# Window attention with two scans: values computed once per token and gathered through device memory

## What was changed

Values are computed once per token: each product takes one image row of 32 tokens as its weights, and four rows stand on the four quarters of the partitions of `v_ps`; 8 calls of 8 products each. A scratch in device memory, `v_windows`, holds for every strip 34 columns x 6 rows of keys. Four transfers per pair of strips store the drained values there (two bodies, the rows that the strips above and below share), and two transfers per strip load the 60 keys of each block. The border values (constant, as the border pixels are zero but for position and bias) are made by four products in the head and stored by eight transfers. A key's number now runs by column, so the scores are written with a stride of 6 elements, and the mask is reordered once. The windows on ScalarE go, three warming products in the head give way to the border products, and two key jobs of image 1 stand in other slots. The diff, cut (declarations and semaphores are left out):

```diff
...
-    V_ROWS, V_PAIRS = [(0, 12), (12, 24), (24, HP)], NB // 2
-    V_KEYS = KC * max(r1 - r0 for r0, r1 in V_ROWS)
-    WIN_SLOTS = [-1, 0, 3, 7, 8, 10]
-    V_SLOTS = [0, 1, 1, 2, 4, 5, 7, 8, 9, 10, 11, 12]
+    V_PAIRS = STRIPS // 2
+    V_SLOTS = [-1, 0, 2, 4, 7, 8, 10, 11]
+    V_STORES = 4
     EPS, SCALE = 1e-5, float(depth) ** -0.5
...
-             (8, "early"): ("K", 1, 1, 0), (8, "mid"): ("K", 1, 1, 1), (10, "early"): ("K", 1, 2, 0), (10, "mid"): ("K", 1, 2, 1),
-             (11, "early"): ("G2", 0)}
+             (8, "early"): ("K", 1, 1, 0), (9, "early"): ("K", 1, 1, 1), (10, "early"): ("K", 1, 2, 0),
+             (11, "early"): ("G2", 0), (11, "mid"): ("K", 1, 2, 1)}
...
-        mask = fixed_in[:, P:P + NK].unsqueeze(1).broadcast_to([P, heads, NK])
+        by_column = sb("by_column", [P, NK])
+        mask = by_column[:, :].unsqueeze(1).broadcast_to([P, heads, NK])
...
-        xw = sb("xw", [CA, 2, NB, V_KEYS])
         q_sb = sb("q_sb", [P, 2, 2, QC])
         DS = depth + 1
-        v_tok = sb("v_tok", [P, 2, NB, 2, HG, DS])
+        v_tok = sb("v_tok", [P, 2, 2, 2, HG, DS])
+        v_edge = sb("v_edge", [2 * W + HP, 2, 2, HG, DS])
+        v_windows = nc.dram_tensor("v_windows", (STRIPS, WP, KR, 2 * HG * DS), f32, kind="Internal").ap()
...
-        def value_parts(s):
-
-            i, n = divmod(s, STRIPS)
-            parts = [(len(V_ROWS) * i + g, max(r0, BR * n), min(r1, BR * n + KR)) for g, (r0, r1) in enumerate(V_ROWS)]
-            return [p for p in parts if p[1] < p[2]]
+        def stored_pairs(i, n):
+
+            return range(V_PAIRS * i + max(n - 1, 0) // 2, V_PAIRS * i + min(n + 1, STRIPS - 1) // 2 + 1)
...
         def loads_of(s):
 
-            return 16 * sum(2 * len(value_parts(n)) for n in range(s % VALUE_BUFS, s + 1, VALUE_BUFS))
...
+            return 16 * 2 * (s // VALUE_BUFS + 1)
...
+            def store_values(m):
+
+                i, t = m // V_PAIRS, 2 * (m % V_PAIRS)
+                for n in range(max(t - 1, 0), min(t + 3, STRIPS)) if i else ():
+                    sp.wait_ge(v_loaded[n % VALUE_BUFS], loads_of(n))
+                sp.wait_ge(v_ready, m + 1)
+                tokens = v_tok[:, m % 2].rearrange("k t e j d -> k t (e j d)")
+                for n in range(2):
+                    sp.dma_start(v_windows[t + n, 1:1 + W, 1:1 + BR, :].rearrange("c r n -> r c n"), tokens[:, n]).then_inc(v_stored[m % 2], 16)
+                above, below = slice(max(t - 1, 0), t + 1), slice(t + 1, min(t + 3, STRIPS))
+                sp.dma_start(v_windows[above, 1:1 + W, KR - 1, :].rearrange("n c x -> c n x"), tokens[0:W, above.start + 1 - t:2]).then_inc(v_stored[m % 2], 16)
+                sp.dma_start(v_windows[below, 1:1 + W, 0, :].rearrange("n c x -> c n x"), tokens[P - W:P, 0:below.stop - t - 1]).then_inc(v_stored[m % 2], 16)
+
+            edge = v_edge[:, :].rearrange("k t e j d -> k t (e j d)")
+
+            def store_edges():
+
+                for column, k0, side in ((0, 2 * W, 0), (WP - 1, 0, 1)):
+                    sp.wait_ge(edge_ready, side + 1)
+                    if side == 0:
+                        sp.dma_start(v_windows[0, 1:1 + W, 0, :], edge[0:W, 0]).then_inc(edges_stored, 16)
+                    sp.dma_start(v_windows[:, column, 1:1 + BR, :], edge[k0 + 1:k0 + 1 + H, side]).then_inc(edges_stored, 16)
+                    sp.dma_start(v_windows[:, column, 0, :], edge[k0:k0 + H:BR, side]).then_inc(edges_stored, 16)
+                    sp.dma_start(v_windows[:, column, KR - 1, :], edge[k0 + BR + 1:k0 + HP:BR, side]).then_inc(edges_stored, 16)
+
             def load_values(s):
 
+                i, n = divmod(s, STRIPS)
                 after(sp, pv_done, s - VALUE_BUFS + 1)
-                for g, r0, r1 in value_parts(s):
-                    sp.wait_ge(v_ready, V_PAIRS * (g + 1))
-                    n, first = divmod(s, STRIPS)[1], V_ROWS[g % len(V_ROWS)][0]
-                    dst, src = KC * (r0 - BR * n), KC * (r0 - first)
-                    for e in range(2):
-                        sp.dma_start(v_sb[KPAD * e + dst:KPAD * e + dst + KC * (r1 - r0), s % VALUE_BUFS, :, e].rearrange("k b j d -> k b (j d)"),
-                                     v_tok[src:src + KC * (r1 - r0), g % 2, :, e].rearrange("k b j d -> k b (j d)")).then_inc(v_loaded[s % VALUE_BUFS], 16)
-
+                sp.wait_ge(edges_stored, 16 * 7)
+                if n == STRIPS - 1:
+                    sp.wait_ge(last_edge_stored, 16)
+                for m in stored_pairs(i, n):
+                    sp.wait_ge(v_stored[m % 2], 16 * V_STORES * (m // 2 + 1))
+                first = v_windows[n, 0:1, 0:1, 0:1]
+                for e in range(2):
+                    keys = bass.AP(tensor=first.tensor, offset=first.offset + HG * DS * e, ap=[[2 * HG * DS, NK], [BC * KR * 2 * HG * DS, NB], [1, HG * DS]])
+                    sp.dma_start(v_sb[KPAD * e:KPAD * e + NK, s % VALUE_BUFS, :, e].rearrange("k b j d -> k b (j d)"), keys).then_inc(v_loaded[s % VALUE_BUFS], 16)
+
+            sp.wait_ge(ones_made, 2)
+            store_edges()
+            store_values(0)
             sp.wait_ge(values_zeroed, 1)
-            sp.wait_ge(ones_made, 1)
             for s in range(SLOTS):
+                if s == 2:
+                    sp.dma_start(v_windows[STRIPS - 1, 1:1 + W, KR - 1, :], edge[W:2 * W, 0]).then_inc(last_edge_stored, 16)
+                for m in range(1, len(V_SLOTS)):
+                    if s == min(n for n in range(SLOTS) if m in stored_pairs(*divmod(n, STRIPS))):
+                        store_values(m)
                 load_values(s)
...
-                            dst = by_head(dst)[:, :, 0:NK].rearrange("p h (r w) -> p h r w", w=KC)
+                            dst = by_head(dst)[:, :, 0:NK].rearrange("p h (w r) -> p h r w", r=KR)
...
+            def values_of(tokens, k0, t):
+                k1 = k0 + tokens.shape[1]
+                dst = v_ps[k0:k1, heads * depth * t:heads * depth * (t + 1)].rearrange("k (e j d) -> k e j d", e=2, d=depth)
+                return nc.tensor.matmul(dst, tokens, wv.rearrange("c (j e d) -> c e j d", e=2, d=depth), start=True, stop=True)
+
+            def edge_values():
+
+                values_of(xp_img[0][:, 0, 1:1 + W], 0, 0)
+                values_of(xp_img[0][:, HP - 1, 1:1 + W], W, 0)
+                values_of(xp_img[0][:, :, 0], 2 * W, 0)
+                values_of(xp_img[0][:, :, WP - 1], 0, 1).then_inc(edge_done, 1)
+
             def values(m):
-                g, pair = divmod(m, V_PAIRS)
-                i, part = divmod(g, len(V_ROWS))
-                r0, r1 = V_ROWS[part]
+                i, t = m // V_PAIRS, 2 * (m % V_PAIRS)
                 after(pe, v_ready, m)
-                pe.wait_ge(win_ready, g + 1)
-                for t in range(2):
-                    dst = v_ps[0:KC * (r1 - r0), heads * depth * t:heads * depth * (t + 1)].rearrange("k (e j d) -> k e j d", e=2, d=depth)
-                    done = nc.tensor.matmul(dst, xw[:, g % 2, 2 * pair + t, 0:KC * (r1 - r0)], wv.rearrange("c (j e d) -> c e j d", e=2, d=depth),
-                                            start=True, stop=True)
+                pe.wait_ge(edge_ready, 2)
+                pe.wait_ge(xp_ready, 2 * i + (1 if t == 0 else 2))
+                for n in range(2):
+                    for r in range(BR):
+                        done = values_of(xp_img[i][:, 1 + BR * (t + n) + r, 1:1 + W], W * r, n)
                 done.then_inc(v_done, 1)
...
-            keep_busy(2, pt_ps)
+            pe.wait_ge(weights_in, 16)
+            pe.wait_ge(pos_in[0], 16)
+            pe.wait_ge(borders_zeroed, 1)
+            edge_values()
             pe.wait_ge(drift_made, 1)
             for g in range(2):
                 done = nc.tensor.matmul(scan_ps[0:2, 0:C], wv_pos[:, g, :], wo[:, g, :], start=(g == 0), stop=(g == 1))
             done.then_inc(drift_done, 1)
-            keep_busy(1, pt_ps)
-            pe.wait_ge(weights_in, 16)
-            pe.wait_ge(pos_in[0], 16)
-            pe.wait_ge(borders_zeroed, 1)
             pe.wait_ge(xp_ready, 1)
             run_job(("K", 0, 0, 0))
             queries(0)
             run_job(("K", 0, 0, 1))
+            values(0)
             pe.wait_ge(drift_made, 2)
             nc.tensor.matmul(op_ps[0:C, 0:W + H], drift[:, :], pos[:, :], start=True, stop=True).then_inc(drift_done, 1)
...
-                for m in pairs_at(s)[:-1]:
-                    values(m)
...
                     scan_product(0, k)
                 if s + 1 < SLOTS:
                     queries(s + 1)
+                for m in pairs_at(s):
+                    values(m)
                 if s == 2:
                     pe.wait_ge(lines_made, 1)
                     weighted(0)
                 job_slot(s, "early")
                 job_slot(s, "mid")
-                for m in pairs_at(s)[-1:]:
-                    values(m)
...
-            def windows(g):
...
-                act.wait_ge(xp_ready, 2 * i + 2)
```

(52 more changed lines are left out.)

## The computation

```python
def _L0_conv_ref(x, Wq, bq, Wk, bk, Wv, bv, Wo, bo):        # x: (16, 32, 32, 96), 8 heads of 32
    kv_in = _local_window_kv(x, 3)                          # zero-padded 3 x 3 patches and their 2 offsets
    q = jnp.einsum('bxyc,chd->bxyhd', x, Wq) + bq
    k = jnp.einsum('bxykc,chd->bxykhd', kv_in, Wk) + bk
    v = jnp.einsum('bxykc,chd->bxykhd', kv_in, Wv) + bv
    attn = jax.nn.softmax(jnp.einsum('bxyhd,bxykhd->bxyhk', q, k) * scale, axis=-1)
    return jnp.einsum('bxyhd,hdc->bxyc', jnp.einsum('bxyhk,bxykhd->bxyhd', attn, v), Wo) + bo

x = x + _L0_conv_ref(_gn(x), ...)
x = x + _L1_conv_ref(_gn(x), A, Bv, Cv, Dv, res_scale)      # h = h @ A + Bv * x_t; y = Cv * h + (Dv + res) * x_t
```

## Baseline

| | |
|---|---|
| time, median of 3 runs | 114.22 us (114.05 to 114.62) |
| the profiled execution | 114.42 us, span 112.9 us on its slowest core |
| granted TensorE clock | 0.992 to 1.0 on all cores |
| TensorE busy (weight loads) | 104.6 us, 93% (85.3 us, 76%) |
| VectorE, ScalarE, GpSimd busy | 64%, 58%, 40% |
| chain of waits | 74% TensorE, 7% ScalarE, 5% VectorE, 4% issue, 4% DMA |
| transfers | 10164 packets, 6.45 MB |

### One profiled run, no edit

How to read it: one execution, slowest core, us unless ns; L and a number is a source line. 1 busy time by engine, 2 the same in 40 slices (tenths; PEclk the granted TensorE clock), 3 DMA queues, 4 the chain that set the end, 5 groups by cost and what they waited for, 6 DMA issues and landing times.

```text
span 112.9 us, 3985 instructions; the slowest of 8 cores (112.1 to 112.9 us)
## 1 busy us (share of the span) xinstructions
PE 104.6 (93%) x1613; PEld 85.3 (76%) x1613; DVE 71.9 (64%) x181; ACT 64.9 (58%) x133; POOL 44.6 (40%) x53
## 2 busy tenths in 40 slices
PE   6999999699999989999989999899988999899970
PEld 6998668578788867777867878486966888579960
DVE  0256462456579688765665759887546878966870
ACT  0071877639745645778466668837363325693951
POOL 7008779612130538321303057330323007568840
PEclk9999999999999999999999999999999999999999
DMA  2852000431530025000440143221300000000033
GB/s 49 228 126 78 0 6 0 135 111 31 142 101 10 3 70 142 4 6 0 115 110 20 29 115 110 57 62 34 90 6 0 9 3 0 0 0 9 0 139 139
DMA packets 10164, 6.45 MB, mean 57 GB/s; under 512 B 1337, under 2 KB 9913, under 8 KB 10146
## 3 DMA queue, kind: packets, MB, share of 16 engines
q1 hardware_dynamic: 10002, 6.00, 19.3%
q10 hardware_dynamic: 144, 0.20, 0.7%
HBM read 1.36 MB, written 0.79 MB: 19 GB/s over the span
## 4 chain that ended last, share of the span: by engine, by line
PE 74%; ACT 7%; DVE 5%; issue 4%; DMA 4%; DVEq 2%; SPq 1%; POOL 1%; ACTq 0%
PE v_ps L478 9%; PE qt_ps L467 9%; PE op_ps L502 8%; PE score_ps L457 6%; PE pt_ps L489 5%; PE pt_ps L615 5%; PE job_ps L547 5%; PE op_ps L526 4%; PE scan_ps L601 4%; PE score_ps L601 4%; DMA v_sb<-v_tok 4%; ACT state L792 3%; PE qt_ps L512 2%; PE qt_ps L601 2%; PE scan_ps L547 2%
## 5 line engine op out<-in xcount | busy, mean ns | idle before, releaser
L1139 POOL TENSOR_TENSOR probs<-probs,mx 128x480 f32<-128x480 f32 (+1 forms) x17 | 16.0, 944 | 45.6 <-DVE mx L906 45.6
L900 DVE TENSOR_TENSOR probs<-score_ps,fixed_in 128x480 f32<-128x480 f32 (+1 forms) x17 | 10.6, 623 | 9.4 <-PE score_ps L457 9.4
L748 ACT ACTIVATE v_tok<-v_ps 120x512 f32<-120x512 f32 (+1 forms) x12 | 7.2, 597 | 9.6 <-PE v_ps L478 8.0
L478 PE MATMUL v_ps<-weights,xw 99*120 99x256 f32 (+1 forms) x48 | 12.5, 384 | 0.1
L739 ACT ACTIVATE q_sb<-qt_ps 128x256 f32<-128x256 f32 x16 | 6.1, 384 | 11.1 <-PE qt_ps L467 11.1
L467 PE MATMUL qt_ps<-xp,weights 99*128 99x128 f32 x64 | 12.0, 310 | 0.0
L502 PE MATMUL op_ps<-v_sb,pt_sb 128*32 128x66 f32 x480 | 10.1, 223 | 1.4 <-issue 0.9
L502 PEld LDWEIGHTS op_ps<-v_sb,pt_sb 128*32 128x32 f32 x480 | 7.7, 108 | 4.7 <-issue 4.1
L906 DVE TENSOR_REDUCE mx<-probs 128x8 f32<-128x480 f32 (+1 forms) x17 | 10.6, 623 | 0.5
L734 ACT ACTIVATE probs<-probs 128x480 f32<-128x480 f32 (+1 forms) x17 | 9.8, 577 | 1.8 <-POOL probs L1139 1.8
L457 PE MATMUL score_ps<-k_bd,q_sb 64*32 64x120 f32 x512 | 10.6, 270 | 0.0
(11 more groups left out here) (138 smaller groups left out, 212.2 us busy)
## 6 DMA issues: line engine op xcount, KB each, us to landing
v_sb<-v_tok SPq DMA_DIRECT2D x24, 123.8 KB, 2.6
out<-by_token SPq DMA_DIRECT2D x4, 192.0 KB, 1.9
v_sb<-v_tok SPq DMA_DIRECT2D x8, 82.5 KB
by_token<-in_x SPq DMA_DIRECT2D x1, 384.0 KB, 4.1
v_sb<-v_tok SPq DMA_DIRECT2D x8, 41.2 KB
weights<-in_weights SPq DMA_DIRECT2D x1, 297.0 KB
by_token<-in_x ACTq DMA_DIRECT2D x1, 192.0 KB, 3.5
by_token<-in_x SPq DMA_DIRECT2D x1, 192.0 KB, 3.7
```

The costliest lines, as they stand in the source:

```text
L478: done = nc.tensor.matmul(dst, xw[:, g % 2, 2 * pair + t, 0:KC * (r1 - r0)], wv.rearrange("c (j e d) -> c e j d", e=2, d=depth), start=Tru ...
L900: nc.vector.tensor_tensor(by_bank(probs[:, s % 2, heads_of(g), 0:NK], g), scores_of(g), by_bank(mask[:, heads_of(g)], g), ALU.add)\
L1139: nc.gpsimd.tensor_tensor(scores, scores, mx[:, s % 2, heads_of(g)].unsqueeze(2).broadcast_to(list(scores.shape)), ALU.subtract)\
```

## On the chip

The edit cost 8.0% of the run time.

The changed kernel takes 123.72 us (median of 4 runs), the kernel before took 114.27 us beside it: ratio 1.080, 95% interval 1.077 to 1.083, 9.4 us slower.

What follows compares the result with a forecast made beforehand. TensorE, busy 93% of the span, was taken as the bound. Terms -3.4 +0.3 +0.4 +2.5 gave -0.2 us; a removed wait and lighter ScalarE gave back some 0.4 more: 113.6 us, range 111.0 to 118.5.

Steps and rivals of the forecast that it cites:

- TensorE bounds the slots.: All slots: TensorE, busy 93% of the span and 74% of the chain, sets the time, so removed products shorten it.
- The way of the values, +2.5 us: Head, SyncE's queue: storing and reloading values makes strip 0 about 1 us late, strip 1 near 28 us; stalls cost 2.5 us.
- the load's 2.6 us: SyncE's queue: time after which a load of four blocks lands in the kernel before; stores were given 2 to 2.5 us.
- Value products, -3.4 us: TensorE: twelve value calls making 10.3 us become eight of about 0.86 us, 6.9 us together, saving 3.4 us.
- The head, +0.3 us for border products and +0.4 us for their drains: Head: border products cost 0.3 us more than the warming ones; their two drains delay the first scores about 0.4 us.
- From slot 4 on the loads are ahead again: Slot 4 onward: loads of values arrive ahead of need again, so the stalls of about 2.5 us stay in the head.
- The way to the other side: Scores' writes at a stride of 6 elements: if their 10.6 us grew by 40%, the time would be 117.8 us.
- The second way: SyncE's queue: if a store holds it as long as a load (0.85 us), the time again ends at 117.8 us.

## Review

### Why the prediction was wrong

The prediction was 113.6 us in a range of 111.0 to 118.5, faster likelier than slower; the kernel took 123.7. The main cause of the outcome is the values' new round trip through device memory, late for the weighted sums of the first strips: with the same transfers but loads that wait for no store, the kernel took 116.1 us, 7.6 us less, and with only the first three strips' loads freed in this way 118.3 us, 2.6% above the kernel before where the changed kernel is 8.0% above it.

- **"TensorE bounds the slots."** Right for the kernel before (93% busy). After, the chain goes through transfers for 23%, and TensorE stands still ahead of the first two weighted sums (2.8 and 2.1 us on the slowest core).
- **The way of the values, +2.5 us: the step that failed most.** Its mechanism was right: the issues one behind the other on SyncE's queue, the wait for the landing, the sums of strips 0 and 1 late. The size was off. I gave the border stores 2.2 us of the queue; they took 4.4. I gave the landing of the value stores 2 to 2.5 us; the queue waited 30.4 us for it in 8 times, 3.8 us each. In the profiled core the load of strip 0 was issued at 20.7 us and its sum started at 24.6, where I had the values in place near 22; for strip 1 it was 28.6 and 31.5 us, against the 28 us that I had as the arrival. I had 2.5 us for all of this; without the waits for stores the kernel is 7.6 us faster.
- **Why the stores landed late.** I took the load's 2.6 us for it, or a plain store's. Two body stores of a pair, which run over 4 rows in the scratch as their outer dimension, replaced by four stores that run over 32 columns there, brought the average wait from 3.8 to 1.4 us and the time to 120.9 us; the two added issues take back some of it (from the first store of a pair to the load behind it 4.6 us instead of 6.1). The Trainium skill, page "DMA: Bandwidth & Descriptors", section "Why a DMA increments its semaphore by 16 and not by 1", says that a transfer runs on the largest number of engines up to 16 that divides the slowest dimension on both sides; by that rule the body stores would use 4 and the stores by row 16. The shorter wait agrees with it; no row here counts the engines of a transfer. The stores also became more and smaller, and no run tells the two apart.
- **The queue's order.** I had the second stores behind the first load, and did not see that they were ready long before (drained at 16.1 us, issued at 22.6). Issued one strip earlier, the kernel took 122.6 us: worth about 1.7 points of the ratio. With the stores by row as well it was 123.6 us, slower than with the stores by row alone: the first load then stands behind all of them, and the first weighted sum came at 24.3 us instead of 22.7 (core 3). Pushing one trip forward pushes another back while one queue carries both.
- **The clock, absent from my sum.** After the hole near 23 us TensorE's granted clock fell to about half for nearly 4 us, and again from 32 us. In one execution with the stores by row, two cores that started the sum of strip 1 within 0.17 us of each other were 1.65 us apart at the next one and 1.6 us apart at the end; behind that sum one was granted the full clock and the other half of it for about 3 us. So a hole is paid for beyond its length, and the slowest of eight cores sets the time. In the changed kernel the first low stretch costs little, as TensorE then waits 1.5 to 2.6 us for the load of strip 1 in any case; the second costs about 1.5 us (5.67 us from the sum of strip 1 to the next on core 3, 4.16 in the kernel whose loads wait for no store). Blank products in both holes lifted the clock, but on seven of eight cores the load of strip 1 took longer to land in that run (its sum came 2.0 us later on core 3), and the time stayed at 124.6 us; the eighth core had its load in time and a span of 117.9 us. Why the load took longer stays open.
- **Value products, -3.4 us: mis-sized.** Four passes do run abreast, as I had argued from the weighted sums, but a call takes 1.00 us, not 0.86, and the key product behind it 0.2 us more than without (0.77 against 0.57 us of the chain). Eight calls thus come to an estimated 9.6 us against 10.3 for the twelve before, a saving of 0.7 us.
- **A saving in a slot need not be one in the time.** In slot 5, where the value call was dropped, the projection waited 0.80 us instead, and the slot took 4.82 us where it had taken 4.69. Such waits came to 1.9 us, 0.5 before. They are a part of the 1.7 us by which the kernel whose loads wait for no store is still slower than the kernel before. The largest piece there, 0.8 us, is again a load: that of strip 1, behind the second stores on the queue, took 5.1 us to land, and its sum waited 0.86 us.
- **The head, +0.3 us for border products and +0.4 us for their drains: too much.** The first scores came 1.1 us later (core 3: 11.94 and 13.00 us), but 1.0 us of that is the first value call, which now stands ahead of them and is counted with the value products. The scores of strip 2 started at 19.39 us before and 19.37 after: nothing of the head was left by then.
- **"From slot 4 on the loads are ahead again": nearly.** With the first three loads freed, the sum of strip 9 still waited 1.23 us for its load; in the changed kernel, which was 5 us later there, it waited 0.47.
- **The way to the other side** that I named, slower writes of the scores, did not happen: 10.4 us after, 10.6 before. The page "SBUF — State Buffer" of the Trainium skill, section "Door 1: The DMA port swizzle", says that a non-contiguous pattern in PSUM slows matmuls significantly. For fp32 products with an output stride of 6 elements this kernel shows no such cost, and the measurement decides. The second way, stores that hold the queue as long as a load, did not happen either: a body store held it 0.53 us, a load of the kernel before 0.85. It was their landing that was long.

### What to carry to other kernels

When data takes a new way through device memory, write down the first round trip as a chain of its own, issue by issue on the queue that carries it, with the landing of a store of that very shape; the first tiles have no slack from buffers, and here the pipeline got back nothing of what it lost there (5.8 us at strip 2, 6.2 us at the end of the core). Take the form and the number of transfers as seriously as their bytes. Before counting a removed product as gain, look whether the next one in that slot would wait for another engine anyway.

### What the runs showed of the hardware that was not expected

- The same bytes stored by six transfers of a pair instead of four landed sooner: 1.4 us against 3.8 us of waiting after the last issue, and 4.6 against 6.1 us from the first store to the next load.
- SyncE's queue was held 0.44 us (median) by a load of four blocks from device memory and 0.85 us by the loads from on-chip memory in the kernel before; a border store of 8.2 to 33 KB held it 0.3 to 0.75 us.
- Products that write with a stride of 6 fp32 elements ran as fast as contiguous ones (270 ns mean both times).
- The granted clock differed between cores of one execution (0.971 to 0.999), and the spans followed it (119.3 to 115.8 us). After holes of 2.49 and 2.44 us it stayed at 1.0 on one core and fell to half on another.
